# A first unit in four pieces, a reordered last unit and a ninth input slot in a block attention kernel

### What does this kernel compute?

```python
y = jnp.einsum('oc,bchw->bohw', w_ptg, x) + b_ptg[None, :, None, None]
y = jnp.pad(y, ((0, 0), (0, 0), (0, H8div - H8), (0, W8div - W8)))
y = pixel_unshuffle(y, LBS)               # LBS = 8
yg = pixel_unshuffle(y, BS)               # BS = 4
yb = yg.transpose(0, 2, 3, 1).reshape(-1, C3, BS, BS)
yb = yb.transpose(0, 2, 3, 1).reshape(Nb, BS * BS, C3)
...
sa = jax.nn.softmax(jnp.einsum('bik,bjk->bij', qn, qt), axis=2)
o = jnp.einsum('bij,bjc->bic', sa, g)
...
out = jnp.einsum('oc,bchw->bohw', w_out, o) + b_out[None, :, None, None]
return out + x
```

### What does the change do?

The first unit of x lies in HBM in four pieces (half h, piece k of its columns) and is loaded by four transfers, with the weights behind the first of them. It is projected piece by piece (`project_first`, `keep_first`): twelve parts of half the width in place of six. In the last unit the output projection of the unit before follows both mixes. X has nine slots in place of eight. The host lays out the first unit in the new order and reads it back.

```diff
--- before.py
+++ after.py
@@ -24,7 +24,7 @@
     ROWS = PATCH // HALVES
     GROUPS = 2
     UNITS = len(units)
-    SLOTS = 8
+    SLOTS = 9
 
     TILE = 32
     TOK = 128
@@ -85,11 +85,21 @@
 
         PROJECTIONS = [(0, Q), (0, K), (0, G), (1, Q), (1, G), (1, K)]
         PARTS = len(PROJECTIONS)
+
+
+        PIECES = 2
+        PIECECOLS = PARTCOLS // PIECES
+        FIRST_PROJECTIONS = [(0, 0, Q), (0, 0, K), (0, 0, G), (0, 1, Q), (0, 1, K), (0, 1, G),
+                             (1, 0, Q), (1, 0, G), (1, 0, K), (1, 1, Q), (1, 1, G), (1, 1, K)]
         SCORE_BANK, PT_BANK, MIX_BANK, PROJ_BANK, OUT_BANK, WARM_BANK = 0, 1, 0, 2, 4, 3
 
         def proj_bank(u, j):
 
-            return PROJ_BANK + (j if u == 0 else j % 2)
+            return PROJ_BANK + j % (PARTS if u == 0 else 2)
+
+        def parts_before(u):
+
+            return PARTS * (u + 1) if u else 0
 
         def out_bank(u, h):
 
@@ -97,6 +107,7 @@
 
         x_loaded = [[sem(f"x_loaded_{s}_{h}") for h in range(HALVES)] for s in range(SLOTS)]
         out_stored = [[sem(f"out_stored_{s}_{h}") for h in range(HALVES)] for s in range(SLOTS)]
+        piece_loaded = [sem(f"piece_loaded_{h}") for h in range(HALVES)]
         w_loaded = sem("w_loaded")
         rest_loaded = sem("rest_loaded")
         zero_made = sem("zero_made")
@@ -154,7 +165,17 @@
             return t[first:first + 128 * part_size(u)].rearrange("(p f) -> p f", p=128)
 
         def slot_part(u, h):
-            return X[:, u % SLOTS, h * part_size(u):(h + 1) * part_size(u)]
+            first = h * ROWS * PARTCOLS * TOK
+            return X[:, u % SLOTS, first:first + part_size(u)]
+
+        def piece(h, k):
+            size = part_size(0) // PIECES
+            return slot_part(0, h)[:, k * size:(k + 1) * size]
+
+        def dram_piece(t, h, k):
+            size = 128 * part_size(0) // PIECES
+            first = (PIECES * h + k) * size
+            return t[first:first + size].rearrange("(p f) -> p f", p=128)
 
         def slot_rows(u, h, r, count):
             return slot_part(u, h)[:, r * row_size(u):(r + count) * row_size(u)]
@@ -170,9 +191,11 @@
             first = slice(0, at["bias"].stop)
             rest = slice(at["bias"].stop, params.shape[1])
 
-            load(0, 0)
+            sp.dma_start(piece(0, 0), dram_piece(x, 0, 0)).then_inc(piece_loaded[0], 16)
             sp.dma_start(par[:, first], params[:, first]).then_inc(w_loaded, 16)
-            load(0, 1)
+            sp.dma_start(piece(0, 1), dram_piece(x, 0, 1)).then_inc(x_loaded[0][0], 16)
+            sp.dma_start(piece(1, 0), dram_piece(x, 1, 0)).then_inc(piece_loaded[1], 16)
+            sp.dma_start(piece(1, 1), dram_piece(x, 1, 1)).then_inc(x_loaded[0][1], 16)
             sp.dma_start(par[:, rest], params[:, rest]).then_inc(rest_loaded, 16)
             for u in range(1, SLOTS):
                 for h in range(HALVES):
@@ -223,15 +246,29 @@
             act.wait_ge(zero_made, 1)
             nc.scalar.activation(E[:, 0, 0:1], zero[:, 0:1], ACT.Exp)
 
+            def keep_first():
+
+                end = wide[0] - 1
+                for j, (h, k, kind) in enumerate(FIRST_PROJECTIONS):
+                    act.wait_ge(projected, j + 1)
+                    made = PS[:, proj_bank(0, j), 0:PIECECOLS * ntoks[0]].rearrange(
+                        "p (c t s) -> p c t s", c=PIECECOLS, s=SIDE)
+                    col = PARTCOLS * h + PIECECOLS * k
+                    kept = QKG[:, kind, 0, col:col + PIECECOLS, :].rearrange("p c (t s) -> p c t s", s=SIDE)
+                    nc.scalar.activation(kept[:, :, 0:end, :], made[:, :, 0:end, :], ACT.Identity,
+                                         bias=bias[:, kind:kind + 1])
+                    nc.scalar.activation(kept[:, :, end, :], made[:, :, end, :], ACT.Identity,
+                                         bias=bias[:, END_BIAS + kind:END_BIAS + kind + 1]).then_inc(qkg_kept, 1)
+
             def keep(u, first, last):
                 g = u % GROUPS
                 for j in range(first, last):
                     h, kind = PROJECTIONS[j]
-                    act.wait_ge(projected, PARTS * u + j + 1)
+                    act.wait_ge(projected, parts_before(u) + j + 1)
                     made = PS[:, proj_bank(u, j), 0:row_size(u)].rearrange("p (c t s) -> p c t s", c=PARTCOLS, s=tall[u])
                     kept = QKG[:, kind, g, PARTCOLS * h:PARTCOLS * (h + 1), :].rearrange(
                         "p c (t s) -> p c t s", s=SIDE)[:, :, 0:wide[u], 0:tall[u]]
-                    if u in (0, LAST):
+                    if u == LAST:
 
                         end = wide[u] - 1
                         nc.scalar.activation(kept[:, :, 0:end, :], made[:, :, 0:end, :], ACT.Identity,
@@ -259,7 +296,7 @@
                 act.dma_start(dram_part(out, u, h), slot_part(u, h)).then_inc(out_stored[u % SLOTS][h], 16)
 
             act.wait_ge(w_loaded, 16)
-            keep(0, 0, PARTS)
+            keep_first()
             exponential(0)
             act.wait_ge(pads_made, KINDS)
             keep(1, 0, 3)
@@ -309,7 +346,10 @@
                                         inverse[:, g:g + 1], None, ALU.mult).then_inc(normed, 1)
 
             def turn_g(u):
-                dve.wait_ge(qkg_kept, PARTS * u + PROJECTIONS.index((HALVES - 1, G)) + 1)
+                if u:
+                    dve.wait_ge(qkg_kept, parts_before(u) + PROJECTIONS.index((HALVES - 1, G)) + 1)
+                else:
+                    dve.wait_ge(qkg_kept, FIRST_PROJECTIONS.index((HALVES - 1, PIECES - 1, G)) + 1)
                 if u == LAST:
                     dve.wait_ge(pads_made, 2 * KINDS)
                 g = u % GROUPS
@@ -365,21 +405,31 @@
             keep_warm(START_WARM_UPS)
             pe.wait_ge(w_loaded, 16)
 
+            def project_first():
+                for j, (h, k, kind) in enumerate(FIRST_PROJECTIONS):
+                    if kind == Q:
+                        pe.wait_ge(x_loaded[0][h] if k else piece_loaded[h], 16)
+                    if j >= PARTS:
+                        pe.wait_ge(qkg_kept, j - PARTS + 1)
+                    size = PIECECOLS * ntoks[0]
+                    for r in range(ROWS):
+                        mm = nc.tensor.matmul(PS[quarter(r), proj_bank(0, j), 0:size], W[:, kind, :],
+                                              piece(h, k)[:, r * size:(r + 1) * size], start=True, stop=True)
+                    mm.then_inc(projected, 1)
+
             def project(u, first, last):
                 for j in range(first, last):
                     h, kind = PROJECTIONS[j]
                     if kind == Q:
                         pe.wait_ge(x_loaded[u % SLOTS][h], times(u))
-                    if u:
-
-                        pe.wait_ge(qkg_kept, PARTS * u + j - 1)
+                    pe.wait_ge(qkg_kept, parts_before(u) + j - 1)
                     for r in range(ROWS):
                         mm = nc.tensor.matmul(PS[quarter(r), proj_bank(u, j), 0:row_size(u)], W[:, kind, :],
                                               slot_rows(u, h, r, 1), start=True, stop=True)
                     mm.then_inc(projected, 1)
 
             def score(u):
-                pe.wait_ge(qkg_kept, PARTS * (u + 1))
+                pe.wait_ge(qkg_kept, parts_before(u + 1))
                 if u == LAST:
                     pe.wait_ge(pads_made, 2 * KINDS)
                 if u:
@@ -424,7 +474,9 @@
                 for q in range(TILES):
                     size = tile_size(u, q)
                     mixes = OF[quarter(q), g, :, PARTCOLS * h:PARTCOLS * (h + 1), :]
-                    if tall[u] == SIDE:
+                    if u == 0:
+                        mixes = mixes.rearrange("p r (k c) t -> p k r (c t)", k=PIECES)
+                    elif tall[u] == SIDE:
                         mixes = mixes[:, :, :, 0:size]
                     else:
                         mixes = mixes.rearrange("p r c (t s) -> p r (c t) s", s=SIDE)[:, :, :, 0:tall[u]]
@@ -432,7 +484,7 @@
                                           mixes, start=True, stop=True)
                 mm.then_inc(out_made, 1)
 
-            project(0, 0, PARTS)
+            project_first()
             score(0)
             pe.wait_ge(ident_made, 1)
             pe.wait_ge(rest_loaded, 16)
@@ -449,12 +501,10 @@
                 else:
                     project(u + 1, 4, 5)
                 mix(u, 0)
-                if last:
-                    project_out(u - 1, 1)
-                else:
+                if not last:
                     project(u + 1, 5, PARTS)
                 mix(u, 1)
-                if u and not last:
+                if u:
                     project_out(u - 1, 1)
                 if u + 2 < UNITS:
                     project(u + 2, 0, 2)
...
@@ -551,7 +615,9 @@
-        pixels = [pixels_of(padded[image], unit).reshape(-1) for unit in units[part]]
+        pixels = [pixels_of(padded[image], unit) for unit in units[part]]
```

(13 more changed lines are left out.)

### Where does the old version spend its time?

The page is one execution under the profiler, slowest core; times in us unless marked ns, Lnnn a source line. Parts: engine busy times, 40 slices in busy tenths (PEclk is TensorE's granted clock), DMA queues, the critical chain, the costliest instruction groups (busy, mean ns, idle before and its releaser), DMA issues.

```text
span 204.3 us, 5344 instructions; the slowest of 8 cores (200.3 to 204.3 us)
## 1 busy us (share of the span) xinstructions
PE 176.3 (86%) x2087; PEld 56.9 (28%) x2087; DVE 137.7 (67%) x240; ACT 77.5 (38%) x158; POOL 4.0 (2%) x19
## 2 busy tenths in 40 slices
PE   6497989999999999999999999999987699968400
PEld 1123232424242323233242323232312324233100
DVE  0004238879796979788687878888759557975940
ACT  2065635343535453444343443535342343500000
POOL 4000000000000000000000000000000300000000
PEclk9999999999999999999999999999999999999955
DMA  5999999999999999999999999999999999999692
GB/s 148 266 303 333 340 337 352 335 396 306 342 333 321 333 321 328 334 326 313 317 314 338 330 321 322 334 322 332 319 330 349 374 365 367 345 320 337 248 389 103
DMA packets 9527, 65.59 MB, mean 321 GB/s; under 512 B 1184, under 2 KB 1312, under 8 KB 5408
## 3 DMA queue, kind: packets, MB, share of 16 engines
q1 hardware_dynamic: 4896, 32.69, 54.6%
q10 hardware_dynamic: 4608, 32.57, 40.4%
HBM read 32.69 MB, written 32.57 MB: 319 GB/s over the span
## 4 chain that ended last, share of the span: by engine, by line
PE 44%; DMA 32%; DVE 13%; issue 4%; ACT 2%; DVEq 0%; ACTq 0%; SPq 0%
PE PS L377 26%; DMA out<-X 14%; DMA X<-x 14%; DVE X L333 9%; PE PS L431 7%; PE PS L410 6%; PE PS L391 4%; DMA par<-params 3%; DVE OF L321 3%; ACT QKG L237 2%; PE PS L397 1%; DVE GT L316 1%; DVEq L48 0%; ACT QKG L239 0%; DVE S L289 0%
## 5 line engine op out<-in xcount | busy, mean ns | idle before, releaser
L377 PE MATMUL PS<-X,par 128*32 128x512 f32 (+2 forms) x768 | 96.3, 601 | 6.9 <-DMA X<-x 3.7
L333 DVE SCALAR_TENSOR_TENSOR X<-PS,par,X 128x512 f32<-128x512 f32 (+2 forms) x128 | 84.3, 722 | 0.0
L242 ACT ACTIVATE QKG<-PS,par 128x496 f32<-128x496 f32 (+1 forms) x84 | 57.1, 681 | 69.2 <-PE PS L377 66.7
L316 DVE STREAM_TRANSPOSE GT<-QKG 128x1024 f32<-128x1024 f32 x16 | 19.9, 1245 | 32.5 <-ACT QKG L239 16.6
L431 PE MATMUL PS<-OF,par 32*128 32x512 f32 (+2 forms) x256 | 36.6, 625 | 4.5 <-DVE X L333 3.5
L377 PEld LDWEIGHTS PS<-X,par 128*32 128x32 f32 x768 | 19.3, 110 | 60.9 <-issue 59.3
L321 DVE STREAM_TRANSPOSE OF<-PS 128x1024 f32<-128x1024 f32 x16 | 20.0, 1249 | 5.5 <-PE PS L410 5.5
L391 PE MATMUL PS<-QKG 128*64 128x64 f32 x512 | 19.2, 225 | 4.0 <-issue 2.4
L391 PEld LDWEIGHTS PS<-QKG 128*64 128x64 f32 x512 | 16.6, 137 | 17.4 <-issue 17.4
L410 PE MATMUL PS<-GT,PT 32*32 32x256 f32 x512 | 21.4, 386 | 0.1
L431 PEld LDWEIGHTS PS<-OF,par 32*128 32x128 f32 x256 | 10.6, 182 | 13.8 <-issue 13.5
(11 more groups left out here) (19 smaller groups left out, 16.9 us busy)
## 6 DMA issues: line engine op xcount, KB each, us to landing
X<-x SPq DMA_DIRECT2D x16, 1024.0 KB, 27.4
out<-X ACTq DMA_DIRECT2D x16, 1024.0 KB, 22.7
X<-x SPq DMA_DIRECT2D x14, 992.0 KB, 28.5
out<-X ACTq DMA_DIRECT2D x14, 992.0 KB, 25.0
X<-x SPq DMA_DIRECT2D x2, 768.0 KB, 25.8
out<-X ACTq DMA_DIRECT2D x2, 768.0 KB, 7.4
par<-params SPq DMA_DIRECT2D x1, 64.0 KB, 9.6
par<-params SPq DMA_DIRECT2D x1, 51.5 KB, 6.5
```

The lines of the kernel that those rows point to most:

```text
L242: nc.scalar.activation(kept, made, ACT.Identity, bias=bias[:, kind:kind + 1]).then_inc(qkg_kept, 1)
L316: nc.vector.transpose(GT[:, g, :, :, :].rearrange("p q c f -> p c q f"), QKG[:, G, g, :, :].rearrange("p c (q t) -> p c q t", q=TILES)).th ...
L333: nc.vector.scalar_tensor_tensor(out=place, in0=made, scalar=bias[:, OUT_BIAS:OUT_BIAS + 1], in1=place, op0=ALU.add, op1=ALU.add).then_inc ...
L377: mm = nc.tensor.matmul(PS[quarter(r), proj_bank(u, j), 0:row_size(u)], W[:, kind, :], slot_rows(u, h, r, 1), start=True, stop=True)
```

### What were the times without the change?

| what | value |
|---|---|
| time, median of 2 executions | 205.03 us (203.9 to 206.16) |
| time of the profiled execution | 205.83 us |
| span of the profiled core (slowest; the others 200.3 to 203.5) | 204.3 us |
| TensorE busy | 176.3 us (86%) |
| VectorE busy | 137.7 us (67%) |
| ScalarE busy | 77.5 us (38%) |
| TensorE idle, ended by a load of x | 3.7 us, 4 times, longest 1.8 |
| TensorE idle, ended by the load of the weights | 3.0 us |
| moved from and to HBM | 32.69 MB and 32.57 MB |
| queue of loads, queue of stores: share of the DMA engines' time | 54.6% and 40.4% |
| landing of a load of x, of a store (median of 1 MB ones) | 27.4 us, 22.7 us after issue |

### What was predicted before the run?

The prediction saw TensorE and the DMA engines both full in the body, with transfers the tighter later. It summed 205.03 - 1.9 (end) - 0.3 (start) = 202.8 us, range 200.2 to 205.0.

### Did it help?

The kernel now needs 1.4% more time.

The changed kernel took 208.09 us (median of 11 executions, 206.16 to 210.5), the kernel before 204.62 us (10 executions, 203.74 to 206.16). The ratio is 1.0141, with a 95% interval of 1.0103 to 1.0178: slower, by a small amount that is clear of the noise. (The medians take in all executions; the ratio leaves out those in which one die ran longer at a lower clock, and those more than 1.5% above the fastest.) The forecast was 202.8 us.

What follows compares the result with a forecast made beforehand.

Steps and rivals of the forecast that it cites:

- The gain at the start: First unit: weights land 1.6 us earlier behind half as much x, and its scores gain about as much.
- longer waits for x give back only most of the gain at the start: Late in the kernel: unchanged transfer bytes turn most of the 1.6 us into TensorE waits; 0.3 us stay.
- The ninth slot at 0: Loads of x: issued about one unit earlier, they only stand longer in line; counted as 0 us.
- The end at 1.9 us: Last unit: with both mixes ahead, the last transposition and adds come 1.9 us earlier, and the stores can follow.
- The way to slower: Late loads lose transfer time to earlier stores; 3.7 us of waits double, the end gains nothing: 208.7 us, chance 0.03.

Runs made afterwards that it cites:

- the split loads alone: Kernel before, its two loads of unit 0 issued as four of half the width, TensorE waiting for both parts of a half, projection unchanged; ratio 1.0053 (1.0019 to 1.0088).

### Why was the prediction wrong?

The change made the kernel 1.4% slower (ratio 1.0141, interval 1.0103 to 1.0178), where 202.8 us, about 1% faster, was forecast. The main cause is the projection of the first unit in pieces. It lets the first store move 4.4 us earlier, and from that moment loads and stores each get half of the transfers. The loads, which the late units wait for, then end later, compute ends later, and the DMA engines stand without stores to move in the last 20 us. The pieces alone, without the ninth slot and the new order, measured 1.0167 (1.0098 to 1.0235). With one store held back by 5 us the same kernel measured 1.0021 (0.9988 to 1.0054) on another chip, beside 1.0168 (1.0120 to 1.0216) for the whole change on that chip. The whole change with that store held back measured 1.0072 (1.0040 to 1.0105). So the early store is between half and nearly all of the loss; the rest is open.

- **The gain at the start** was put at 1.6 us. TensorE did begin 2.4 us earlier (5.6 in place of 8.0 us, mean of the cores), but the pieces then came one by one: on the slowest core TensorE idled 2.44 us for the second, and the scores started 0.2 us later than before. In the mean they started 1.0 us earlier (15.2 in place of 16.2).
- **That longer waits for x give back only most of the gain at the start, so that 0.3 us stay.** This is the step that failed. The direction was right, the size was not, as the step counted only the bytes. An earlier store is not neutral: it takes 0.335 - 0.163 = 0.172 MB per us from the loads, which at 0.163 MB per us need 1.05 us for it. So, by this estimate, each us by which the first store is early makes the loads end about 1 us late. Measured: first packet 4.4 us earlier and last load 4.3 us later in the changed kernel; 5.0 earlier and 5.5 later with the pieces alone, against the ninth slot alone on the same chip; 5.4 later and 5.5 earlier with unit 0 stored a unit later, against the same. TensorE's waits for x rose from 2.4 to 6.6 us, those after 30 us from 2.0 to 4.6, and the last transposition of the mix started 2.2 us later: more than twice the gain of 1.0 us was given back. The traced execution of the changed kernel (206.22 us) is one of its fastest, and its last store ended no later than before. In the traces of two slower ones, the pieces alone (210.95 us) and the changed kernel once more (212.77 us), the late waits are 7.9 and 7.4 us, and the DMA engines idle 6.8 and 5.2 us at the end, against 3.7.
- **The lag of the first store** had no term at all. Of the 4.4 us, only 1.35 come from the earlier issue (34.4 to 33.1 us). The rest is the time from the start of the issue to the first packet: 6.9 us before, 7.0 with the ninth slot alone or the split loads alone, and 3.9 to 4.1 in every kernel with the pieces. All of this difference lies in the issue itself, which kept ScalarE's queue for 3.3 us before (mean of the cores; 3.04 on the profiled one) and 0.38 us in every kernel with the pieces. From the end of the issue to the first packet it was 3.5 to 3.7 us in all ten traces. The kernel before was holding its first store back without anyone having written so.
- **The ninth slot at 0** was right. Alone it measured 1.0010 (0.9968 to 1.0052). The loads were issued earlier and only stood longer in line: a load of 1 MB took 38.5 us to land in place of 27.4.
- **The end at 1.9 us** failed as well. With the new order in the last unit alone, the chain from the add to the last transposition became 1.5 us shorter on the profiled core, but the time did not move (1.0024, interval 0.9993 to 1.0055). The step took a DMA share of 0.64 in the last 15.8 us as room for the stores. That mean held a full stretch, a gap and the drain of the last store; in the kernel that stores unit 0 a unit later, where TensorE had finished at 190 us, the transfers still ran at 0.94 up to 200 us.
- **The way to slower** that the prediction named, stores that come earlier and take transfer time from the late loads, is what happened. It was priced at 208.7 us, and the kernel took 208.09. It was given 3 chances in 100, while a body with the DMA engines at 1.00 and a late load in the chain of waits was the condition under which it works. That the two times are so close is partly luck: the price doubled the 3.7 us of waits, and no reason was given why stores should come earlier.

What stays open: why the issue of the first store is held for about 3 us without the pieces and not with them. SyncE was not issuing loads at that time: on the profiled core of the kernel before, it issued none from 27.2 to 51.3 us, and the store's issue stood from 35.5 to 38.5. The split of the transfers alone doesn't free it (7.0 us from issue to first packet), nor does a later issue of the store bring it back (3.9 us at 43.2 us as well); the new place of the weights among the transfers was not tried apart. The split also has a price of its own: the split loads alone measured 1.0053 (1.0019 to 1.0088). TensorE started 0.8 us later there than with the ninth slot alone on the same chip, and about 0.15 MB, or half a us, less had moved by 140 us (44.23 against 44.39 MB); which of the two it is was not settled. And the changed kernel with its first store held back measured 1.0072 (1.0040 to 1.0105) and the pieces alone so held 1.0021 (0.9988 to 1.0054); these were on different chips, and what the difference is due to was not settled.

### What carries over to other kernels?

Where the transfers are full and loads and stores share them evenly, as here, the time at which stores begin is a scheduling decision: a store issued as soon as its data are ready takes half of the rate from loads that compute will wait for. Before starting anything earlier, ask what it will make start earlier, and whose share that takes. And look at both ends of the kernel: compute that ends sooner gains only if the store queue is empty by then (DMA share well below 1 while TensorE is busy), and compute that ends later costs only if the queue runs dry. Holding stores back has its own price: with unit 0 stored a whole unit later, TensorE hardly waited for late loads (0.1 us), but the stores ended 11.5 us after the last add, and the ratio was 1.0064. No run here beat the kernel before.

### What did the runs show of the hardware?

- A queue of loads and a queue of stores, both with work, moved the same bytes per us to within 1% over 90 us (14.62 and 14.63 MB), 0.325 MB per us together, beside 0.335 for the loads alone. The Trainium skill's "DMA: Bandwidth & Descriptors", section "Issuing engines are not separate DMA queues", says that transfers interleave on the same DMA engines whichever engine issued them; that the sum stayed about the same when the second queue came in agrees.
- The first store behind a full queue of loads took 2.7 to 4.2 us to issue on ScalarE in the kernels without the pieces (3.04 on the profiled core of the kernel before, which moved its first packet 6.9 us after the start of the issue, mean of the cores), and took 0.38 us and 3.9 us in the changed one, with more loads outstanding in the latter (by issued less landed bytes, about 9.3 MB against 6.6). From the end of the issue to the first packet, both took about 3.5 us.
- In the kernel before, the records of the granted clock of the profiled core begin only at 13.2 us; the 1.00 that the view gives for 8.2 to 13.5 us stands almost wholly for a stretch without a record. Equal parts of the first projection started every 1.7 us there until 13.3 us, and every 0.86 us from then on, twice as fast, as from the lower of the clock's two levels to the upper (1.2 and 2.4 GHz). On the three cores whose records begin before 6 us they took 0.86 us from the first one. Where the record is missing, the spacing of equal matmuls is the better sign.
